# Square roots as exp(ln(x)/2) in attention, and ScalarE's table loads placed by hand

**Profile.** How to read it: one execution, slowest core, us unless ns; L and a number is a source line. 1 busy time by engine, 2 the same in 40 slices (tenths; PEclk the granted TensorE clock), 3 DMA queues, 4 the chain that set the end, 5 groups by cost and what they waited for, 6 DMA issues and landing times.

```text
span 1745.6 us, 25522 instructions
## 1 busy us (share of the span) xinstructions
PE 1620.5 (93%) x8992; PEld 1100.8 (63%) x8992; DVE 908.3 (52%) x2086; ACT 823.3 (47%) x986; POOL 535.8 (31%) x573
## 2 busy tenths in 40 slices
PE   7989999899997999988987999999999999999986
PEld 5743357433574335753336777778888888888875
DVE  7866359763497534973547557572212212212356
ACT  3567745677355774557754333332222222222353
POOL 1004410144101431014335344554444444433100
PEclk9989999899998999989999999999999999999998
DMA  9210000400004000041016444534887897886697
GB/s 360 81 43 1 1 1 15 83 1 1 2 2 96 1 0 1 1 97 49 24 48 152 155 160 161 174 135 142 253 226 203 226 253 202 218 251 145 172 233 182
DMA packets 89072, 198.63 MB, mean 114 GB/s; under 512 B 13071, under 2 KB 13199, under 8 KB 87040
## 3 DMA queue, kind: packets, MB, share of 16 engines
q1 hardware_dynamic: 61440, 135.52, 22.7%
q0 software_dynamic: 27520, 61.61, 17.4%
HBM read 130.25 MB, written 77.79 MB: 119 GB/s over the span
## 4 chain that ended last, share of the span: by engine, by line
PE 62%; DVE 20%; issue 7%; ACT 6%; DMA 3%; POOL 1%; DVEq 0%; ACTq 0%; SPq 0%; POOLq 0%
PE ps_att L474 14%; PE ps_ffn L69 7%; PE ps_att L449 7%; PE ps_ffn L71 7%; PE ps_ffn L70 7%; PE ps_ffn L1416 7%; PE ps_ffn L1427 3%; DVE ss L765 3%; PE ps_att L489 2%; ACT probs L544 2%; PE ps_ffn L1406 2%; PE ps_att L69 1%; DVE kT L817 1%; PE ps_att L71 1%; PE ps_att L70 1%
## 5 line engine op out<-in xcount | busy, mean ns | idle before, releaser
L544 ACT ACTIVATE probs<-ps_att,tau_sb 128x1024 f32<-128x1024 f32 x288 | 331.0, 1201 | 119.9 <-PE ps_att L449 119.6
L350 POOL TENSOR_TENSOR probs<-probs,tri 128x256 f32<-128x256 f32 x256 | 189.3, 762 | 394.7 <-ACT probs L544 394.6
L474 PE MATMUL ps_att<-probs,v_now 128*33 128x512 f32 (+3 forms) x1536 | 287.1, 501 | 8.7 <-POOL probs L350 8.1
L867 DVE COPY sums<-ps_att 33x512 f32<-33x512 f32 x128 | 88.0, 687 | 207.2 <-PE ps_att L474 205.2
L69 PE MATMUL ps_ffn<-hT_now,weights 128*128 128x512 f32 x384 | 173.9, 453 | 15.3 <-DVE prod_sh L1614 10.2
L474 PEld LDWEIGHTS ps_att<-probs,v_now 128*33 128x33 f32 x1536 | 75.9, 112 | 169.7 <-issue 108.6
L449 PE MATMUL ps_att<-qT,kT 128*128 (+4 forms) x768 | 158.9, 338 | 23.2 <-ACT probs L544 15.7
L1244 POOL DMA_INDIRECT tok<-pair,cell x128 | 134.2, 1049 | 128.3 <-DVE cell L1671 91.7
L69 PE MATMUL ps_att<-weights,hT_hi 128*128 128x512 f32 x384 | 163.2, 425 | 6.4 <-DVE hT_lo L746 2.7
L1288 POOL DMA_INDIRECT acc<-y,tok_tab x64 | 101.3, 1583 | 202.0 <-DMA acc<-y,tok_tab 146.5
L449 PEld LDWEIGHTS ps_att<-qT,kT 128*128 128x128 f16 (+1 forms) x768 | 63.4, 99 | 144.3 <-issue 91.5
(11 more groups left out here) (198 smaller groups left out, 2868.9 us busy)
## 6 DMA issues: line engine op xcount, KB each, us to landing
w_gu<-in_L_ffn_Wg SPq DMA_DIRECT2D x64, 256.0 KB, 3.0
w_gu<-in_L_ffn_Wu SPq DMA_DIRECT2D x64, 256.0 KB, 3.6
w_d<-in_L_ffn_Wd SPq DMA_DIRECT2D x64, 256.0 KB, 4.4
hT<-hT_route SPq DMA_DIRECT2D x7, 2048.0 KB, 7.1
hT_now<-hT POOLq DMA_DIRECT2D x7, 2048.0 KB, 8.4
out<-att POOLq DMA_DIRECT2D x16, 512.0 KB, 6.4
h<-h_sh SPq DMA_DIRECT2D x8, 1024.0 KB, 5.3
acc<-acc SPq DMA_DIRECT2D x8, 1024.0 KB, 8.5
```

What stands on the lines that cost most here:

```text
L350: last = pool.tensor_tensor(block_at, block_at, tri[:].unsqueeze(1).broadcast_to([P, 2, P]), ALU.mult)
L474: last = pe.matmul(ps[s * ODD:s * ODD + VW, BANK_SUM + f, col:col + n * P], v_now[:, slot, s, kb, :], probs_of(c, s)[:, at:at + n * P], st ...
L544: act.activation(probs[:, place_of(c), :], ps[:, at:at + 2, :].rearrange("p a b -> p (a b)"), ACT.Exp, bias=tau_sb[:, 2:3], scale=tau_sb[: ...
L867: dve.tensor_copy(sums[rows, f * BANK:(f + 1) * BANK], ps[rows, BANK_SUM + f, :]).then_inc(sums_done, 1)
```

**Starting point.**

| what | value |
|---|---|
| time, median of 3 runs | 1746.43 us (1745.33 to 1748.11) |
| the profiled execution's own time, and its span | 1747.33 us, 1745.6 us |
| TensorE matmul busy | 1620.5 us (93%) |
| VectorE busy | 908.3 us (52%) |
| ScalarE busy | 823.3 us (47%) |
| chain that ended last | PE 62%, DVE 20%, issue 7%, ACT 6%, DMA 3%, POOL 1% |
| table loads in attention, by the line they stand before | L544: 8, L529: 5, L573: 3, L607: 1 |
| table loads in the feed-forward part | L1488: 17, L1462: 13, L1481: 8 |

**Reference program.**

```python
x = x + _layernorm(_L0_attn_ref(_layernorm(x), wq, wk, wv, tau, nu))
x = x + _layernorm(_L0_ffn_ref(_layernorm(x), Wr, router_bias, Wg, Wu, Wd, Sg, Su, Sd))
# x: (4, 1024, 512) f32

def _layernorm(x, eps=1e-05):
    return (x - mean(x)) / jnp.sqrt(var(x) + eps)

def _L0_attn_ref(x, wq, wk, wv, tau, nu):       # 16 heads of 32
    q, k, v = x @ wq.T, x @ wk.T, x @ wv.T      # split into heads
    q, k, v = (_l2norm(q), _l2norm(k), _l2norm(v))   # v / (norm + 1e-8)
    scores = einsum('bhqd,bhkd->bhqk', q, k) * tau[0]
    p = softmax(where(causal, scores, -inf))
    return einsum('bhqk,bhkd->bhqd', p, v) * nu[0]

def _L0_ffn_ref(x, ...):
    # softmax over 64 experts, the top 4 of each token, at most 128 tokens each
    # h = silu(xb @ Wg) * (xb @ Wu); yb = h @ Wd, weighted and added up;
    # plus two shared experts: silu(x @ Sg) * (x @ Su) @ Sd
```

**Patch.** In attention each `Sqrt` activation becomes two, `Ln` and then `Exp` with scale 0.5, with a wait on a semaphore between them. One table set, loaded at the start of ScalarE's program, holds both and also serves the softmax. In the feed-forward part the sets are loaded by explicit instructions: the set with Sqrt ahead of each root's wait, the set with Exp ahead of the wait of each router exponential, and the set with Silu behind each of them.

```diff
+LN_EXP_SET, SILU_SET, ROOT_SET = "natural_log_exp_and_others", "silu_and_others", "sqrt_and_others"
...
         def scalar(act):
+            act.preload_act_table_set(LN_EXP_SET)
             act.sem_inc(exp_ready, 2)
+
+            def sqrt(out, x, by_ln, done, n):
+
+                act.activation(out, x, ACT.Ln).then_inc(by_ln, 1)
+                act.wait_ge(by_ln, n)
+                act.activation(out, out, ACT.Exp, scale=0.5).then_inc(done, 1)
 
             def ln_sqrt(n, b):
                 act.wait_ge(ln_ve[n], b + 1)
-                act.activation(root[:, n, :], ve[:, n, :], ACT.Sqrt).then_inc(ln_root[n], 1)
+                sqrt(root[:, n, :], ve[:, n, :], act_ln[n], ln_root[n], b + 1)
...
-                        act.activation(nrm[:, heads], ss[:, heads], ACT.Sqrt).then_inc(nrm_ready, 1)
+                        sqrt(nrm[:, heads], ss[:, heads], act_qkv, nrm_ready, b * TB + t + 1)
...
-                        act.activation(nrm[:, QK:], ss[:, QK:], ACT.Sqrt).then_inc(nrmv_ready, 1)
+                        sqrt(nrm[:, QK:], ss[:, QK:], act_v, nrmv_ready, b + 1)
...
-            act.activation(root[:, 0, 0:SOON], ve[:, 0, 0:SOON], ACT.Sqrt).then_inc(first_root, 1)
+            sqrt(root[:, 0, 0:SOON], ve[:, 0, 0:SOON], act_first, first_root, 1)
...
             def ln_sqrt(n):
+                if n <= 2 * LAST:
+                    act.preload_act_table_set(ROOT_SET)
                 act.wait_ge(ln_ve, n + 1)
                 act.activation(root[:], ve[:], ACT.Sqrt).then_inc(ln_root, 1)
+                if n < 2 * LAST:
+                    act.preload_act_table_set(SILU_SET)
...
             def top_exps(g):
+                act.preload_act_table_set(LN_EXP_SET)
                 act.wait_ge(top_ready, g + 1)
                 act.activation(top_exp[:], top_exp[:], ACT.Exp).then_inc(top_exp_ready, 1)
+                act.preload_act_table_set(SILU_SET)
...
+            act.preload_act_table_set(SILU_SET)
             for t in range(GT):
                 hi_part(0, t)
...
                 if k == TICKS:
+                    act.preload_act_table_set(LN_EXP_SET)
                     tail["root"]()
+                    act.preload_act_table_set(SILU_SET)
```

More of the change, by code:

```diff
@@ L241, in attention_programs @@
         x_first, x_in = sem("x_first"), sem("x_in")
-        first_ve, first_root, dve_first = sem("first_ve"), sem("first_root"), sem("dve_first")
+        first_ve, first_root, dve_first, act_first = (
+            sem(n) for n in ("first_ve", "first_root", "dve_first", "act_first"))
         norm_out, x_copied, h2_stored = sem("norm_out"), sem("x_copied"), sem("h2_stored")
@@ L259, in attention_programs @@
         norm_ready, tau_ready = sem("norm_ready"), sem("tau_ready")
+        act_qkv, act_v, act_ln = sem("act_qkv"), sem("act_v"), two("act_ln")
         dve_setup, dve_x, dve_qkv, dve_head, dve_att = (
```

**Estimate beforehand.** The prediction took TensorE to set the pace in the score stage while exponentials keep ahead, and VectorE's serial steps in the projection stage. Its sum was 1746.4 - 7.8 + 6.3, about 1745; it predicted 1744.5 us, range 1738 to 1751 us.

**Effect.** Run time went down by 0.97%.

| | before | after |
|---|---|---|
| median of 7 runs each | 1745.33 us (1742.02 to 1750.55) | 1728.34 us (1727.99 to 1737.13) |
| profiled execution, span | 1745.6 us | 1728.8 us |

The ratio is 0.9903, with a 95% interval of 0.9884 to 0.9923: the change takes 17 us off, or 1.0%.

What follows compares the result with a forecast made beforehand.

Steps and rivals of the forecast that it cites:

- no measurable change: Whole kernel: a time within 0.2% of before, chance 0.44; faster by over 0.2% had 0.33, slower 0.23.
- The two loads around the layernorm root in the score stage: Second head pair of each batch element: both loads go, a 0.25 us activation comes; 1.5 us gained four times, 6 us.
- The load ahead of the very first exponential: Attention's first exponential: its load stands behind its data, not in idle time; removing it gains 1.3 us.
- The other loads of attention: Rest of attention: loads issued ahead of the wait, mostly in idle time; removing them gains next to nothing, 0.5 us.
- The second activation in the projection stage: Projection tiles: 0.27 us extra, partly hidden in 24 of 32 (3.6 us), unhidden in eight (2.2 us); 5.8 us against.
- The way to the slow side: Projection tiles: logarithm returns late to ScalarE, each pays 0.4 us (12.8 us), buffers return only 4 us; ends at 1755 us.
- The feed-forward part: Feed-forward part: loads rise from 38 to 48, but ScalarE is far from full and loads preceded waits; 0.5 us against.

**Why the prediction was wrong.**

The forecast was no measurable change, 1744.5 us with 1738 to 1751 us; the kernel took 1728.34 us. The cause of the 17 us is that table loads stood in series with work that TensorE was waiting for, in two places, and the change took them out of the way in both: around the layernorm root in the score stage of attention, where they held up the exponentials, and between a layernorm root and the next Silu in the feed-forward part. With attention's part alone the kernel took 1738.84 us against 1746.04 us before, and with the feed-forward part alone 1738.04 us. "Before" was timed three times, at 1745.33, 1746.04 and 1744.81 us, so a difference of under 1 us between two kernels says nothing here. The terms one by one:

1. **The two loads around the layernorm root in the score stage.** The mechanism was right: both loads go, and the exponentials keep ahead of TensorE. The size was wrong, at 1.5 us for each of four places, 6 us in all. With nothing but these loads and the `Sqrt` put back, the kernel took 1741.68 instead of 1728.34 us, 13.3 us more, of which the four places have 10.3 us in the profiled executions. The failed step is "I put the gain at 1.5 us each", which took the idle time ahead of one matmul for the whole price. TensorE's delay was 2.49 us at the place looked at: 1.52 and 0.37 us of idle time, and the rest in scores that came in two pieces and a longer weighing. The loads took 2.57 us of ScalarE and the second activation gives about 0.2 us of that back; the whole of the difference arrived at TensorE. In two of the four places the granted clock was at its lower level of 1.2 GHz for 3.4 us before, and not after, and these gained 3.9 and 4.0 us. With the loads put back the clock stayed up there and the two places lost 2.5 and 2.6 us, so what the loads cost by themselves is some 2.5 us a place, and the rest came with the clock.

2. **The load ahead of the very first exponential**, 1.3 us in favour. It went, as forecast: before, the first exponentials of the kernel stood behind a load of 1.28 us. In the profiled execution the stretch around it became 0.97 us shorter (29.24 to 28.27 us), though it had 2.4 us more at 1.2 GHz.

3. **The other loads of attention, put at 0.5 us.** This was near enough: the kernel that brings seven such loads back with the projection stage's `Sqrt` has its projection stages as short as before (282.49 against 282.25 us).

4. **The second activation in the projection stage**, 5.8 us against. This was right: with `Sqrt` back there alone the kernel took 1723.37 us, 5.0 us less than with the change. In a tile where VectorE works on the low part of the input meanwhile, the time from the start of that work to the reciprocal grew from 0.61 to 0.74 us, by 0.13 us, where 0.15 us had been estimated. The way to the slow side, that each tile pays 0.4 us because the logarithm comes back late, did not come true: the exponential starts 0.27 us after the logarithm.

5. **The feed-forward part, put at 0.5 us against because "loads were ahead of the waits before too".** This is the step that missed most, and in sign. It gave 8 us in favour when it was changed alone (1738.04 against 1746.04 us), although it has nine loads more (48 instead of 39; the forecast had counted 38). The load did stand ahead of the Silu's own wait, but behind the cast that comes before it in ScalarE's order, and that cast waited for VectorE. At such a place ScalarE idled 8.10 us, cast for 0.62 us and then loaded for 1.28 us, while VectorE waited 1.29 us for the Silu and TensorE 1.95 us in the end. The hand-placed load stands right behind the root, where ScalarE idles anyway; the same wait of TensorE is then 0.57 us. With only this one reload placed early the kernel took 1729.14 us, nearly all of the gain, and with only the reload behind the router's exponential placed early 1740.04 us.

6. **The clock, in no term.** In the shared experts the time at 1.2 GHz fell from 27.3 to 13.7 us. Of the 7.1 us that the stage gained, 1.8 us are idle time of TensorE, and 5.3 us are the same matmuls in less busy time (183.33 to 178.03 us). A matmul of 128x512 starts 0.43 us after the one before it at 1.2 GHz and 0.23 us after it at 2.4 GHz (1064.25 to 1064.68 us and 1067.64 to 1067.87 us before), so half of the 13.6 us, 6.8 us, is the most that the clock can give back, and the 5.3 us fit in it. That the late Silu load brings the clock down is borne out in two stretches of 3.4 us each: they stand at the same work in all three kernels that load the Silu set late behind the root, and in none of the five that load it early. The other half of the fall, 6.8 us at 1.2 GHz, is not shown to come from the loads: with attention alone changed the stage stays at 27.3 us, but with the reload early only behind the router's exponential it is at 17.1 us, as with the feed-forward part alone changed, though the stage then takes 202.94 against 197.93 us.

The Trainium skill, page "ScalarE: Activation LUTs", section "What ACT_TABLE_LOAD costs", gives 1283 ns for a load and adds a drain of about 1380 ns, 2.66 us for every switch of sets. The trace agrees with the first: every load is 1283 ns. It does not show the second: before, in the second head pair of batch element 1, the load ahead of the root ends at 364.17, the root starts at 364.18 and ends at 364.39, and the load back starts at 364.41 us. By an estimate from the page's figure two switches would have cost ScalarE 5.3 us; the trace has 2.8 us from the start of the first load to the next exponential at 365.70, and the measurement decides. The same page's section "Table sets: the hidden batching unit" says that one set holds both the logarithm and the exponential, and so it is here: attention runs after the change on a single load.

**What to carry to other kernels.**

A load placed by the compiler stands right ahead of the function that needs it, behind everything else in the engine's order; ask of each load not how busy the engine is but what it did just before and who waits just behind, and put the load right behind the last use of the old set where the engine waits anyway, even if that makes more loads. Price an interruption of two closely coupled engines from one milestone to the same milestone past it, not by the idle time ahead of one instruction. Judge such a trade by stage: logarithm and exponential gained 10 to 13 us in the score stage and lost about 5 us in the projection stage, and the kernel that kept `Sqrt` in the latter was the fastest, at 1723.37 us.

**What the runs showed of the hardware.**

- A short wait of TensorE can cost about twice itself. In one stretch of the shared experts, 1.4 us less of waiting came with 3.4 us less at 1.2 GHz, and the stretch became 2.7 us shorter. It need not: in two head pairs of attention the two loads cost 3.9 and 4.0 us with such a fall of the clock, and 2.5 and 2.6 us in another run without it.
- Two small dependent activations on ScalarE, with a semaphore between them, follow each other closely: the logarithm takes 0.24 us and the exponential starts 0.27 us after it did (257.14 and 257.41 us).
- The load takes 1283 ns wherever it stands and whichever set it brings, and the next activation starts 0.01 to 0.02 us behind it.
